# Cross-attention: keys projected two batches ahead, a bank for each score, key transposes between those of probabilities and the value products

**Profile.** How to read it: one execution, slowest core, us unless ns; L and a number is a source line. 1 busy time by engine, 2 the same in 40 slices (tenths; PEclk the granted TensorE clock), 3 DMA queues, 4 the chain that set the end, 5 groups by cost and what they waited for, 6 DMA issues and landing times. The chain is left out here.

```text
span 2975.4 us, 71768 instructions
## 1 busy us (share of the span) xinstructions
PE 2459.9 (83%) x28837; PEld 1992.8 (67%) x28837; DVE 1713.6 (58%) x3293; ACT 1075.6 (36%) x2279; POOL 820.8 (28%) x742
## 2 busy tenths in 40 slices
PE   3899999999998997676664899999599999655695
PEld 2677777777777776344442688888499999444564
DVE  4666666666666666663464884444455555355623
ACT  1555555555555554322231212222144444211132
POOL 1222222222322221410110344444233333221433
PEclk7999999999999998776676899999799999857798
DMA  3100000000000000000002322111122222002434
GB/s 130 33 15 16 15 17 16 15 18 15 15 19 15 19 15 4 21 2 3 3 2 74 91 66 65 50 49 53 54 67 65 65 65 54 17 4 106 130 92 140
DMA packets 89062, 127.71 MB, mean 43 GB/s; under 512 B 14218, under 2 KB 53044, under 8 KB 87732
## 3 DMA queue, kind: packets, MB, share of 16 engines
q1 hardware_dynamic: 84788, 115.85, 13.7%
q0 software_dynamic: 3840, 8.42, 0.8%
q10 hardware_dynamic: 272, 1.05, 0.2%
HBM read 107.17 MB, written 20.16 MB: 43 GB/s over the span
## 5 line engine op out<-in xcount | busy, mean ns | idle before, releaser
L386 POOL TENSOR_TENSOR xm_krs<-xm_kss,main_neg_half 128x8 f32<-128x8 f32 x64 | 134.4, 2100 | 749.3 <-DVE xm_kss L668 749.3
L422 PE MATMUL xm_KA<-xa_wkvh,xm_cxh 128*128 128x512 f32 x512 | 216.1, 422 | 19.3 <-POOL xm_cxl L391 19.3
L422 PE MATMUL xm_KA<-xa_wkvh,xm_cxl 128*128 128x512 f32 x512 | 202.7, 396 | 0.0
L422 PE MATMUL xm_KA<-xa_wkvl,xm_cxh 128*128 128x512 f32 x512 | 202.5, 396 | 0.0
L1750 POOL TENSOR_TENSOR ffn_gate<-ffn_gate,ffn_cb 128x512 f32<-128x512 f32 x88 | 122.0, 1387 | 249.9 <-ACT ffn_gate L1771 244.6
L1771 ACT ACTIVATE ffn_gate<-ffn_p 128x512 f32<-128x512 f32 (+1 forms) x100 | 60.0, 600 | 338.5 <-PE ffn_p L1696 334.9
L622 ACT ACTIVATE xm_pr<-xm_sm,xm_neg 128x257 f32<-128x257 f32 x256 | 128.9, 505 | 126.7 <-DVE xm_neg L716 126.7
L1836 DVE TENSOR_TENSOR ffn_gate<-ffn_p,ffn_gate 128x512 f32<-128x512 f32 (+1 forms) x100 | 68.9, 689 | 179.8 <-POOL ffn_gate L1750 156.5
L491 PE MATMUL xm_S<-xm_kT,xm_qT 128*128 128x257 f32 x512 | 148.5, 407 | 23.0 <-ACT xm_kT L580 16.7
L2365 POOL TENSOR_TENSOR lm_cxl<-lm_cx,lm_cxh 128x512 fp32r<-128x512 f32 x64 | 82.6, 1291 | 255.2 <-DVE lm_cxh L2583 255.2
L672 DVE TENSOR_TENSOR xm_kb<-xm_kb,xm_krs 128x1024 f32<-128x1024 f32 x64 | 94.1, 1471 | 82.4 <-POOL xm_krs L386 82.4
(11 more groups left out here) (443 smaller groups left out, 6967.5 us busy)
## 6 DMA issues: line engine op xcount, KB each, us to landing
xm_cx<-in_ctxT SPq DMA_DIRECT2D x64, 256.0 KB, 2.7
lm_cx<-in_ctxT SPq DMA_DIRECT2D x64, 256.0 KB, 3.2
lm_v<-dram_la_v_last SPq DMA_DIRECT2D x64, 136.0 KB, 3.3
ffn_cb<-dram_f_comb SPq DMA_DIRECT2D x32, 256.0 KB, 3.3
dram_f_rows<-r_blank SPq DMA_DIRECT2D x6, 1028.0 KB, 8.9
q_xg<-dram_f_rows SPq DMA_DIRECT2D x48, 128.5 KB, 2.3
w_raw<-in_f_W SPq DMA_DIRECT2D x24, 256.0 KB, 3.2
q_back<-dram_f_outs SPq DMA_DIRECT2D x16, 256.0 KB, 3.8
```

Source lines behind the costliest of these rows:

```text
L386: pool.tensor_tensor(krs[:, :], kss[:, :], neg_half[:, 0:2 * NKV], ALU.pow).then_inc(krs_ready, 1)
L422: mm = pe.matmul(out, a, b, start=(i == 0), stop=(i == len(flat) - 1))
```

**Timings so far.**

| | us |
|---|---|
| median of 3 runs (lowest, highest) | 2977.45 (2974.98, 2984.63) |
| the profiled execution's own time | 2977.22 |
| span of its records | 2975.4 |
| TensorE busy in the span | 2459.9 (83%) |
| VectorE busy | 1713.6 (58%) |
| ScalarE busy | 1075.6 (36%) |
| GpSimd busy | 820.8 (28%) |
| TensorE busy, from 200 to 500 us | 276.13 of 300 |
| TensorE busy, from 1000 to 1150 us | 139.05 of 150 |
| TensorE busy, from 1150 to 1170 us | 15.25 of 20 |

**Computes.**

```python
def _L0_xattn_ref(hidden_states, encoder_hidden_states, attention_mask, Wq, bq, Wk, bk, Wv, bv, Wo, qn_w, kn_w):
    NH, NKV, HD, GROUPS = 16, 4, 128, 4
    ...
    q = (hidden_states @ Wq + bq).reshape(b, s, NH, HD).transpose(0, 2, 1, 3)
    k = (encoder_hidden_states @ Wk + bk).reshape(b, se, NKV, HD).transpose(0, 2, 1, 3)
    v = (encoder_hidden_states @ Wv + bv).reshape(b, se, NKV, HD).transpose(0, 2, 1, 3)
    k = jnp.repeat(k, GROUPS, axis=1)
    v = jnp.repeat(v, GROUPS, axis=1)
    q = _rmsnorm(q, qn_w)
    k = _rmsnorm(k, kn_w)
    scores = jnp.einsum('bhsd,bhed->bhse', q, k) * scale + attention_mask[:, None, :, :]
    probs = jax.nn.softmax(scores.astype(jnp.float32), axis=-1).astype(q.dtype)
    out = jnp.einsum('bhse,bhed->bhsd', probs, v)
    return out.transpose(0, 2, 1, 3).reshape(b, s, NH * HD) @ Wo
...
x = x + _L0_xattn_ref(_layernorm(x, axis=-1), ctx_2048, mask_1xSxS2_ff0, ...)
```

**Patch.** Rounded context, its rest and the projected keys get two buffers each, and the keys are projected, squared and summed two batches ahead instead of one; the values stay one batch ahead. The four score tiles of a batch get a PSUM bank each (two of them the banks that the values use later). The transposes of the probabilities go into the first two `KA` banks, and the transposes of the next batch's keys come between them and the value products. The squares move on ScalarE to the end of a batch, behind the copies of the transposed keys and the next context's rounding; the sums of the squares move on VectorE to the end of a batch, behind the addition of the value bias. In the last batch of a group the scaling of the next queries comes after that of the keys, and two of the four transposes of the queries move ahead of the output projection. A staging buffer that is used once, ahead of the loop, is taken from tiles that the loop uses later, its store becomes four stores, and VectorE waits for them before the loop.

```diff
...
             vwg = sc.sb("vwg", [P, D])
             pl = sc.sb("pl", [P, SPG, SQ])
             plT = sc.sb("plT", [P, SPG, SQ])
-            cxh, cxl = (sc.sb(n, [P, CH, SKM], F32R) for n in ("cxh", "cxl"))
-            kb = sc.sb("kb", [P, 2 * NKV, HD])
+            cxh, cxl = ([sc.sb(f"{n}{i}", [P, CH, SKM], F32R) for i in range(2)] for n in ("cxh", "cxl"))
+            kb = [sc.sb(f"kb{i}", [P, 2 * NKV, HD]) for i in range(2)]
...
+            vw_pair = oT[0:B, :, :].rearrange("p (o a) c -> p o (a c)", a=2)
+            vw_at = (vw_pair[:, 0:NKV, :], vw_pair[:, NKV:2 * NKV, :], sm[0:B, :, 0:D], pr[0:B, :, 0:D])
             S = [sc.pb(f"S{i}", [P, BLK]) for i in range(2)]
             KA = [sc.pb(f"KA{i}", [P, BLK]) for i in range(4)]
             T = [sc.pb(f"T{i}", [P, BLK]) for i in range(2)]
+
+            SJ = (S[0], KA[2], KA[3], S[1])
...
                     def group(g, more):
                         for i in range(SPG):
-                            if more or i < SPG - 1:
-                                keys(g * SPG + i + 1)
+                            n = g * SPG + i
+                            if more or i < SPG - 3:
+                                context_rest(n + 3, (i + 1) % 2)
+                            if more or i < SPG - 2:
+                                keys(n + 2)
                             if i == 2 and more:
                                 queries(g + 1)
-                            if more or i < SPG - 2:
-                                context_rest(g * SPG + i + 2, i % 2)
 
...
                     def group(g, more):
                         for i in range(SPG):
                             n = g * SPG + i
-                            nxt = more or i < SPG - 1
+                            has1, has2 = more or i < SPG - 1, more or i < SPG - 2
+                            fresh = i == 1 and more
 
                             pe.wait_ge(kt_last, n + 1)
                             pe.wait_ge(vw_out, QH // 2)
                             for j in range(NKV):
                                 if j % 2 == 0:
                                     pe.wait_ge(kt_out, n * 2 + 1 + j // 2)
-                                if j == 1:
+                                if j in (1, 2):
+                                    pe.wait_ge(v_out, n * 2 + j)
+                                if j == 3:
                                     pe.wait_ge(ot_out, n + 1)
-                                if j >= 2:
-                                    pe.wait_ge(s_out, n * 4 + j - 1)
                                 if i == 0:
                                     pe.wait_ge(qt_out, g * 4 + j + 1)
-                                pe.matmul(S[j % 2][:, 0:SK], qT[:, i, 4 * j:4 * j + 4, :], kT[:, j, :], start=True, stop=True).then_inc(s_ready, 1)
-                            if i == 1 and more:
-
-                                pe.wait_ge(kb_out, n * 2 + 2)
-                                pe.wait_ge(v_out, n * 2 + 2)
-                                queries(g + 1)
-                            if nxt:
-                                pe.wait_ge(cx_cut, n + 4)
-                                pe.wait_ge(kb_out, n * 2 + 1)
-                                if i == 1 and more:
-                                    pe.wait_ge(q_out, g * 4 + 5)
-                                projected(0, 0)
-                                pe.wait_ge(kb_out, n * 2 + 2)
-                                if i == 0:
-                                    pe.wait_ge(wo_added, g + 1)
-                                if i == 1 and more:
-                                    pe.wait_ge(q_out, g * 4 + 6)
-                                projected(0, 1)
-                                pe.wait_ge(v_out, n * 2 + 1)
-                                if i == 1 and more:
-                                    pe.wait_ge(q_out, g * 4 + 7)
-                                projected(1, 0)
-
+                                pe.matmul(SJ[j][:, 0:SK], qT[:, i, 4 * j:4 * j + 4, :], kT[:, j, :], start=True, stop=True).then_inc(s_ready, 1)
+                            if fresh:
+                                queries(g + 1, lambda: pe.wait_ge(s_out, n * 4 + 3))
+                            if has2:
+                                pe.wait_ge(cx_cut, n + 5)
+                                for t in range(2):
+                                    if t == 1 and i == 0:
+                                        pe.wait_ge(wo_added, g + 1)
+                                    if fresh:
+                                        pe.wait_ge(q_out, g * 4 + 5 + t)
+                                    projected(i % 2, 0, t)
+                            if has1:
+                                for t in range(2):
+                                    pe.wait_ge(s_out, n * 4 + 2 + t)
+                                    if fresh:
+                                        pe.wait_ge(q_out, g * 4 + 7 + t)
+                                    projected((i + 1) % 2, 1, t)
                             for h in range(2):
                                 pe.wait_ge(p_ready[h], n + 1)
+                                if has2:
+                                    pe.wait_ge(kb_out, n * 2 + 5 + h)
                                 for j in range(2):
                                     for t in range(2):
-                                        mm = pe.transpose(T[h][:, (j * 2 + t) * P:(j * 2 + t + 1) * P], pr[:, 2 * h + j, t * P:(t + 1) * P], ident[:, :])
+                                        mm = pe.transpose(KA[h][:, (j * 2 + t) * P:(j * 2 + t + 1) * P], pr[:, 2 * h + j, t * P:(t + 1) * P], ident[:, :])
                                 mm.then_inc(pt_ready, 1)
-                                if h == 0 and nxt:
-                                    pe.wait_ge(v_out, n * 2 + 2)
-                                    if i == 1 and more:
-                                        pe.wait_ge(q_out, g * 4 + 8)
-                                    projected(1, 1)
+                            if has1:
+                                keys_turned(n + 1, (i + 1) % 2)
+
                             pe.wait_ge(s_out, n * 4 + 4)
-                            pe.wait_ge(v_out, n * 2 + 2)
-
                             for j in range(NKV):
                                 if j % 2 == 0:
                                     pe.wait_ge(pt_out, n * 2 + 1 + j // 2)
...
                                     mm = pe.matmul(S[1][:, o], V[i % 2][:, t, o], pT[:, j, t, :], start=(j == 0 and t == 0), stop=(j == NKV - 1 and t == 1),
                                                    skip_group_check=True)
                             mm.then_inc(pv_ready, 1)
-                            if nxt:
-                                keys_turned(n + 1)
                             if i == SPG - 1:
 
+                                if more:
+                                    pe.wait_ge(qn_ready, g + 2)
+                                    pe.wait_ge(kt_out, n * 2 + 4)
+                                    queries_turned(0)
+                                    queries_turned(1)
                                 pe.wait_ge(ot_out, n + 2)
-                                if more:
-                                    pe.wait_ge(kb_out, n * 2 + 4)
                                 for h in range(QH):
-                                    mm = pe.matmul(KA[1][:, 0:D], oT[:, h, :], wo[:, h, :], start=(h == 0), stop=False)
+                                    pe.matmul(KA[1][:, 0:D], oT[:, h, :], wo[:, h, :], start=(h == 0), stop=False)
                                     if more and h == QH // 2:
-                                        pe.wait_ge(qn_ready, g + 2)
-                                        pe.wait_ge(kt_out, n * 2 + 4)
-                                        queries_turned(0)
-                                        queries_turned(1)
+                                        for q in (2, 3):
+                                            pe.wait_ge(qt_out, g * 4 + 3 + q)
+                                            queries_turned(q)
                                 pe.wait_ge(plT_ready, g + 1)
                                 pe.wait_ge(vwg_loaded, (g + 1) * 16 * GQ)
                                 pe.matmul(KA[1][:, 0:D], plT[:, :, :], vwg[:, :], start=False, stop=True).then_inc(wo_ready, 1)
-                                if more:
...
 
                 @block.scalar
                 def _(act):
-                    def context(k, use):
+                    def context(n, k, use):
 
                         act.wait_ge(cx_loaded[k], use * 16)
-                        act.activation(cxh[:, :, :], cx[k][:, :, :], ACT.Copy).then_inc(cxh_out, 1)
-
-                    def squares(n):
+                        act.activation(cxh[k][:, :, :], cx[k][:, :, :], ACT.Copy).then_inc(cxh_out, 1)
+
+                    def squares(n, k):
                         for t in range(2):
```

(143 more changed lines are left out.)

20 lines of the change are left out of this document (8 added, 12 removed).

**Predicted.** TensorE was taken to set the pace, leaving at most its idle 79 us to win. Waits of 72 us, less 12 us given back, made 60 us gained: 2917 us, range 2897 to 2950 us.

**Outcome.** New time over old: 0.960, so faster.

The change made the kernel faster: 2859.03 us median (2858.04 to 2859.74) against 2976.22 us (2974.96 to 2984.63) for the kernel before, a ratio of 0.960 with a 95% interval of 0.9582 to 0.9619. That is 117 us, about twice what was forecast. From the start of the first matmul of the cross-attention to that of the last, 114 us of it lie there (57.7 to 1055.5 us now, 58.0 to 1170.3 us before).

What follows compares the result with a forecast made beforehand.

Steps and rivals of the forecast that it cites:

- the idle time as the most that can be won: Cross-attention: no matmul is removed, so only TensorE's idle 36.2 of 500 us can be won, 79 us over the batches.
- the price of the 2.9 us wait: Key transposes waiting for their scaling behind VectorE passes of 2.28 us: longest wait 2.9 us, within 24.3 us of waits.
- TensorE sets the pace: Cross-attention, 500 to 1000 us: TensorE paces it, busy 463.8 us against VectorE's 336.2 and ScalarE's 272.0.
- the waits named: TensorE's waits for scaled keys (24.3 us), transposed keys (7.5) and a score bank (1.3): 33.1 us, over all batches 72 us.
- that term: Sums ahead of VectorE's mask additions, waiting for ScalarE's squares, start the softmax later: 12 us given back in batches without query work.
- The other side: Squares and sums loop through all engines, pacing batches without query projection: 48 x 2.6 = 125 us, about 3023 us; slower: chance 0.07.

**Why the prediction was wrong.**

The direction was right and the size was not: 60 us were forecast, 117 us measured, and 2859 us lies below the range.

**Main cause of the gain.** Two things make up the 117 us. In the last batch of each group VectorE scaled the next queries ahead of the next keys, and TensorE waited 2.87 us for the keys and then ran 3.4 us at half clock. The move of that one pass behind the value bias, alone in the kernel before, took the wait and the half clock away and gave 68 us (ratio 0.977). The remaining 49 us or so come from the other three batches of a group. In the first and the third of them a loop through all engines set the period: scores, mask additions and softmax on VectorE, sums of squares, GpSimd's power, scaled keys, their transposes, their copies, next scores. Keys projected two batches ahead take the scaling out of that loop, and the early key transposes and four score banks shorten what is left. These parts hang together. The early transposes without the keys ahead cost 164 us (ratio 1.055); the keys ahead without the early transposes leave 2977 us (ratio 1.003), although the query scaling is late there too; with two score banks the changed kernel lost 4.05 us a group; four banks alone in the kernel before gave 8.5 us, and they shortened only the second batch of a group, the one with the query projection (by 0.64 of the 1.36 us that the whole change takes off it). The two things overlap, too: with the queries scaled ahead of the keys again, the changed kernel took about 38 us more and not 68.

**Step that failed: the idle time as the most that can be won.** The prediction took TensorE's busy time as fixed, and the idle 36.2 of 500 us, 79 us in all, as the bound. The attention got 114 us shorter with the same matmuls. By the starts of its matmuls a group went from 68.31 to 60.65 us. In these groups (batches 12 to 59) the idle time fell from 5.1 to 1.6 us, which makes 16 x 3.5 = 56 us, near the 60 us forecast; the other 4.1 us of a group were busy time, which the bound had left out. Some 1.7 us of that was the half clock. Some 2.0 us were waits that overlapped the recorded ends of matmuls: the scores of a group took 8.83 us before, with 0.6 us of it idle, and 6.21 us after, with none. The last 0.4 us are not accounted for. In the second batch of a group the scores and the first matmul of the projection behind them stand in the records like this before (start, us, idle time):

```profile
649.56 2.64 PE L491 MATMUL xm_S<-xm_kT,xm_qT 128*128 128x257 f32 x8 [0.34 <-ACT xm_kT L580]
651.86 0.59 PE L422 MATMUL xm_KA<-xa_wqh,xm_xqh 128*128 128x512 f32 x1
```

After, 1.56 us lie between the two starts and not 2.30:

```profile
650.31 0.60 PE L505 MATMUL xm_S<-xm_kT,xm_qT 128*128 128x257 f32 x2
650.75 1.03 PE L505 MATMUL xm_KA<-xm_kT,xm_qT 128*128 128x257 f32 x4
651.62 0.60 PE L505 MATMUL xm_S<-xm_kT,xm_qT 128*128 128x257 f32 x2
651.87 0.59 PE L429 MATMUL xm_KA<-xa_wqh,xm_xqh 128*128 128x512 f32 x1
```

The legend of the profile says that a matmul's end is modelled; the Trainium skill says the same ("Perfetto Trace Analysis", Tensor Engine Instruction): the end is computed from the instruction's size and a delay of SBUF. The trace agrees: the matmuls of a projection start 0.23 us apart and are recorded as 0.39 us long, so a wait of up to 0.16 us behind one of them leaves no idle time in the records.

**Step that failed: the price of the 2.9 us wait.** The prediction saw the wait and, as its cause, VectorE's passes of 2.28 us over the queries, and charged 2.9 us. Half the clock for 3.4 us behind it cost 1.7 us more, 15 times. With four score banks alone in the kernel before, two of 15 groups kept the full clock behind a wait as long, and these took 66.4 and 66.5 us against 67.8 to 68.1. The clock was there to be read: 0.97 to 0.98 in the stage, and 1.00 after. The Trainium skill ("TensorE: Matmul & The Clock Gate", Part 1) states that idling throttles the array to 1.2 GHz and activity releases it to 2.4 GHz. The trace agrees: 0.50 for 3 us behind the wait, 0.99 from 629 us.

The length of the pass is not the whole cause either. The sums of the query squares, 2.28 us too, stand ahead of the key scaling in the batch before, and TensorE waits 0.59 us there, as GpSimd computes its power (1.64 us) meanwhile. Beside the scaling of the queries the same power took 3.61 us, in all 12 groups between 150 and 1000 us, and the key scaling behind it 2.27 us instead of 1.23. So some 2.3 us of the wait go with what these two engines do to each other's times, and not with the length of the pass; in that kernel the half clock followed the wait of 2.87 us only, and never the one of 0.59. No run took the mutual slowing away and left the order as it was.

**Step that failed: TensorE sets the pace.** In two of the three batches of a group without the output projection it did not. In the first batch of a group VectorE ended the scaling of the keys 0.06 us before TensorE began their transposes (start, us, idle time, VectorE and then TensorE):

```profile
646.85 1.22 DVE L672 TENSOR_TENSOR xm_kb<-xm_kb,xm_krs 128x1024 f32<-128x1024 f32 x1 [1.75 <-POOL xm_krs L386]
```

```profile
648.13 1.09 PE L436 MATMUL xm_T<-main_ident,xm_kb 128*128 128x128 f32 x8
```

That is a wait with no idle time listed. With four score banks alone the scores of this batch took 0.42 us less, and its period stayed 12.14 us; the period of the third batch stayed as well.

**What was right.** The direction was, and the waits named, for the scaled and for the copied keys, went to zero. For the copies the means were those named, the value products that now cover them: with the key transposes put back behind the value products, 7.5 us of waits for the copied keys are back in 500 us. For the scaling the means named, squares and sums a batch earlier, were one part only: with the queries scaled ahead of the keys again, 13.2 us of waits are back. The sums and squares do stand ahead of the mask additions and do seem to cost: the transposes of the probabilities took 1.87 us instead of 0.87 in two batches of a group (in these rows the key transposes follow at 615.31 us).

```profile
613.44 0.60 PE L528 MATMUL xm_KA<-main_ident,xm_pr 128*128 128x128 f32 x4
614.82 0.65 PE L528 MATMUL xm_KA<-main_ident,xm_pr 128*128 128x128 f32 x4 [0.78 <-ACT xm_pr L632]
```

If the sums are the reason, which the order of VectorE's rows suggests and no run tried by itself, that term was too small: 12 us were counted, and 16 x 2 x 1.0 = 32 us is what the rows give.

**The other side**, a loop through squares and sums that sets the period (3023 us), did not come about, but it is close by: with the key transposes put back behind the value products VectorE waited 2.08 us for the squares, the third batch of a group took 14.20 us instead of 12.04, and the kernel 2977 us.

**To carry to other kernels.**

Before idle time is taken as the bound of a gain, look at the granted clock behind each long wait and at start-to-start times of the same work in different places; a busy TensorE can hide both half clock and waits. Where one engine ends its pass just as another needs it, suspect a loop through several engines: then a part that shortens something off the loop gives little alone (8.5 us for the banks), and a good reorder can cost 164 us until the loop is cut elsewhere. Look first for one pass in the wrong place, and compare the time of the same instruction beside different partners: a move of two lines gave 68 of the 117 us, and beside the pass that was moved GpSimd's power had taken 3.61 us instead of 1.64.

**Not expected of the hardware.**

GpSimd's power over 128x8 elements took 1.64 us, and 3.61 us beside VectorE's 2.28 us product of two SBUF operands. Beside VectorE's 2.28 us sums, which read one operand, it took 1.64 us, and with that product moved away it took 1.64 us in all 32 cases of a 500 us stretch. The Trainium skill ("GPSIMD Engine Reference", Specifications) states that GpSimd shares its SBUF interfaces with VectorE and meets contention from instructions with two SBUF inputs; the trace agrees.

The length of the wait alone did not settle the clock. A wait of 1.65 us ahead of the key transposes, put back into the changed kernel, brought the half clock in 7 of 12.7 groups. One of 2.87 us brought it in every group of the kernel before, and in 13 of 15 groups of that kernel with four score banks. Two waits of 0.8 us in a group, in the changed kernel, brought it in none between 100 and 1040 us.
